# Memory scores and residual products of a self attention in 64-row tiles

### What is the reference?

```python
q = (x @ Wq.T + bq).reshape(-1, TOTAL, K_DIM)          # 48 slots of 16
q = _ln(q, gq, bq_ln)
scores = jnp.einsum('bnd,nkd->bnk', q, key)            # 64 keys a slot
_, topi = jax.lax.top_k(flat, TOP_K)                   # the best 8
sc = jax.nn.softmax(flat + -1000000.0 * mask, axis=-1).reshape(scores.shape)
out = jnp.einsum('bnk,nkd->bnd', sc, value)            # value products
out = out + q @ Wres.T + bres                          # residual products
out = out @ Wmem.T + bmem
head_k, head_v, head_q = (out[:, :, :H], out[:, :, H:2 * H], out[:, :, 2 * H:])
```

### What does the change do?

A score product is cut in two by rows: rows 0 to 63 with the first 256 columns of the keys, rows 64 to 127 with the other 256, into two PSUM banks. The scores of two steps (both halves of the tokens) are made together, in every second tick, into one PSUM tile of 2 x 512, and leave it in one copy; the score tile in SBUF holds two such pairs. A residual product takes only the 64 rows that hold its pair of slots. In a C step all value products are made first, then all residual products, in an order that changes the row half from one to the next; slot pairs 0 and 1 lie in one bank and 2 and 3 in the other, and the copy of the value heads is made per bank.

```diff
@@ -353,7 +353,8 @@
         qs, ve, r, nw = (sc.sb(n, [P, NT, TOTAL]) for n in ("q_sum", "q_var", "q_rstd", "q_newton"))
         mx, d8 = sc.sb("top8", [P, 2, 8, 8]), sc.sb("top8_shifted", [P, 2, 8, 8])
         s8, r8, nb = (sc.sb(n, [P, 2, 8]) for n in ("sum8", "one_by_sum8", "minus_top"))
-        rep, e, em, sS = (sc.sb(n, [P, k, 8 * NK]) for n, k in (("chosen", 2), ("probs", 2), ("kept", 3), ("scores", 3)))
+        rep, e, em = (sc.sb(n, [P, k, 8 * NK]) for n, k in (("chosen", 2), ("probs", 2), ("kept", 3)))
+        sS = sc.sb("scores", [P, 2, NT, 8 * NK])
         wT = sc.sb("wT", [P, PR, S])
         hk, hq = sc.sb("hk", [P, H // 2, S]), sc.sb("hq", [P, H // 2, S])
         ex, at = sc.sb("ex", [P, 4 * S]), sc.sb("at", [P, 2, 8, P])
@@ -362,7 +363,7 @@
         stats, mv = sc.sb("stats", [P, 2, NT, 6]), sc.sb("mean_var", [P, 2, NT, 2])
         lve, rstd, mr = (sc.sb(n, [P, 2, NT]) for n in ("ln_ve", "ln_rstd", "ln_mean_rstd"))
         power = sc.sb("ln_power", [P, NT])
-        score = [sc.ps(f"score{i}") for i in range(2)]
+        score = sc.ps("score", (P, 2, 512))
         turn, single = sc.ps("turned"), sc.ps("single")
         double = [sc.ps(f"double{i}", (P, 1024)) for i in range(2)]
         (s_set, s_xT, s_xTs, s_q, s_qb, s_sq, s_qs, s_ve, s_lnq, s_r0, s_nw, s_r, s_qn, s_qTp, s_qT, s_sc, s_sS, s_mx, s_rep, s_d8, s_e8, s_s8, s_r8, s_nb, s_e, s_un, s_em,
@@ -534,12 +535,18 @@
         def tensor(pe):
             pe.wait_ge(s_set, 2)
 
-            def scores(n):
-                b, c, t = n // NS, n % NS // 2, n % 2
+            def scores(m):
+
+                b, c = m // QC, m % QC
                 pe.wait_ge(s_qT, 3 * b + c // 2 + 1)
-                if n >= 2:
-                    pe.wait_ge(s_sS, n - 1)
-                nc.tensor.matmul(score[n % 2][:, :], qT[:, b % 2, c, t * P:(t + 1) * P], kblk[:, c % 4, :], start=True, stop=True).then_inc(s_sc, 1)
+                if m >= 1:
+                    pe.wait_ge(s_sS, m)
+                for t in range(NT):
+                    for i in range(2):
+                        r = slice(64 * i, 64 * i + 64)
+                        ins = nc.tensor.matmul(score[:, i, S * t:S * t + S], qT[r, b % 2, c, t * P:(t + 1) * P], kblk[r, c % 4, S * i:S * i + S],
+                                               start=True, stop=True)
+                ins.then_inc(s_sc, 1)
 
             def turn_kept(n):
                 pe.wait_ge(s_em, n + 1)
@@ -554,16 +561,21 @@
                 o = double[seat[use][0]]
                 pe.wait_ge(s_wT, NS * b + 2 * c + 2)
                 free(pe, use)
-                for a in range(4):
+                cells = [(t, a) for t in range(NT) for a in (0, 2, 1, 3)] if c in (2, 3) else [(0, a) for a in (0, 2, 1, 3)]
+                for t, a in cells:
+                    tok = slice(t * P, (t + 1) * P)
                     if c in (2, 3):
-                        for t in range(NT):
-                            to, tok = slice(512 * t + a * P, 512 * t + (a + 1) * P), slice(t * P, (t + 1) * P)
-                            nc.tensor.matmul(o[:, to], wT[:, 4 * c + a, tok], vblk[:, 4 * c + a, :], start=True, stop=False)
-                            ins = nc.tensor.matmul(o[:, to], qT[:, b % 2, c, tok], wr[:, a, :], start=False, stop=True)
+                        to = slice(512 * (a // 2) + S * t + P * (a % 2), 512 * (a // 2) + S * t + P * (a % 2) + P)
+                        nc.tensor.matmul(o[:, to], wT[:, 4 * c + a, tok], vblk[:, 4 * c + a, :], start=(t == 0 and a % 2 == 0), stop=False)
                     else:
-                        to = slice(a * S, (a + 1) * S)
-                        nc.tensor.matmul(o[:, to], vblk[:, (4 * c + a) % 16, :], wT[:, 4 * c + a, :], start=True, stop=False)
-                        ins = nc.tensor.matmul(o[:, to], wr[:, a, :], qT[:, b % 2, c, :], start=False, stop=True)
+                        nc.tensor.matmul(o[:, a * S:(a + 1) * S], vblk[:, (4 * c + a) % 16, :], wT[:, 4 * c + a, :], start=(a % 2 == 0), stop=False)
+                for t, a in cells:
+                    r, tok = slice(64 * (a // 2), 64 * (a // 2) + 64), slice(t * P, (t + 1) * P)
+                    if c in (2, 3):
+                        to = slice(512 * (a // 2) + S * t + P * (a % 2), 512 * (a // 2) + S * t + P * (a % 2) + P)
+                        ins = nc.tensor.matmul(o[:, to], qT[r, b % 2, c, tok], wr[r, a, :], start=False, stop=(t == 1 and a % 2 == 1))
+                    else:
+                        ins = nc.tensor.matmul(o[:, a * S:(a + 1) * S], wr[r, a, :], qT[r, b % 2, c, :], start=False, stop=(a % 2 == 1))
                 ins.then_inc(s_C, 1)
 
             def pairs(use):
@@ -641,26 +653,27 @@
                     if use[0] == "C":
                         mixed(use)
                 if 0 <= T + 2 < NS * NB:
-                    scores(T + 2)
+                    if T % 2 == 0:
+                        scores((T + 2) // 2)
                 for use in order.get((T, "single"), ()):
                     alone(use)
 
         def scalar(act):
             nc.scalar.preload_act_table_set("natural_log_exp_and_others")
 
-            def copy_scores(n):
-                act.wait_ge(s_sc, n + 1)
-                if n >= 3:
-                    act.wait_ge(s_rep, n - 2)
-                    act.wait_ge(s_e, n - 2)
-                nc.scalar.copy(sS[:, n % 3, :], score[n % 2][:, :]).then_inc(s_sS, 1)
+            def copy_scores(m):
+                act.wait_ge(s_sc, m + 1)
+                if m >= 2:
+                    act.wait_ge(s_rep, 2 * m - 2)
+                    act.wait_ge(s_e, 2 * m - 2)
+                nc.scalar.copy(sS[:, m % 2, :, :].rearrange("p t (i k) -> p i t k", i=2), score[:, :, :].rearrange("p i (t k) -> p i t k", t=NT)).then_inc(s_sS, 1)
 
             def probs(n):
                 act.wait_ge(s_nb, n + 1)
                 if n >= 2:
                     act.wait_ge(s_un, n - 1)
                 for k in range(8):
-                    ins = nc.scalar.activation(e[:, n % 2, k * NK:(k + 1) * NK], sS[:, n % 3, k * NK:(k + 1) * NK], ACT.Exp,
+                    ins = nc.scalar.activation(e[:, n % 2, k * NK:(k + 1) * NK], sS[:, n // 2 % 2, n % 2, k * NK:(k + 1) * NK], ACT.Exp,
                                                bias=nb[:, n % 2, k:k + 1], scale=1.0 / TINY)
                 ins.then_inc(s_e, 1)
 
@@ -691,7 +704,10 @@
                     if i in (2, 3):
                         if b >= 1:
                             act.wait_ge(s_AV, 4 * (b - 1) + 2 * (i - 2) + 2)
-                        nc.scalar.copy(v[:, :, 8 * (i - 2):8 * (i - 2) + 8, 0:DH], o[:, :].rearrange("p (t h e) -> p t h e", t=NT, e=DH)).then_inc(s_v, 1)
+                        for k in range(2):
+                            ins = nc.scalar.copy(v[:, :, 8 * (i - 2) + 4 * k:8 * (i - 2) + 4 * k + 4, 0:DH],
+                                                 o[:, 512 * k:512 * k + 512].rearrange("p (t h e) -> p t h e", t=NT, e=DH))
+                        ins.then_inc(s_v, 1)
                     else:
                         if hh(b, i) > 1:
                             act.wait_ge(s_hh, hh(b, i) - 1)
@@ -733,7 +749,8 @@
                 if (b := block_at(T, -12)) is not None:
                     rstd_q(b)
                 if 0 <= T + 1 < NS * NB:
-                    copy_scores(T + 1)
+                    if T % 2 == 1:
+                        copy_scores((T + 1) // 2)
                 if 0 <= T - 1 < NS * NB:
                     top_probs(T - 1)
                     probs(T - 1)
@@ -747,12 +764,12 @@
         def vector(dve):
 
             def tops(n):
-                dve.wait_ge(s_sS, n + 1)
+                dve.wait_ge(s_sS, n // 2 + 1)
                 if n >= 2:
                     dve.wait_ge(s_nb, n - 1)
                     dve.wait_ge(s_d8, n - 1)
                 for k in range(8):
-                    ins = nc.vector.max(mx[:, n % 2, k, :], sS[:, n % 3, k * NK:(k + 1) * NK])
+                    ins = nc.vector.max(mx[:, n % 2, k, :], sS[:, n // 2 % 2, n % 2, k * NK:(k + 1) * NK])
                 ins.then_inc(s_mx, 1)
 
             def replace(n):
@@ -760,7 +777,7 @@
                 if n >= 2:
                     dve.wait_ge(s_un, n - 1)
                 for k in range(8):
-                    ins = nc.vector.match_replace(rep[:, n % 2, k * NK:(k + 1) * NK], mx[:, n % 2, k, :], sS[:, n % 3, k * NK:(k + 1) * NK], 1.0)
+                    ins = nc.vector.match_replace(rep[:, n % 2, k * NK:(k + 1) * NK], mx[:, n % 2, k, :], sS[:, n // 2 % 2, n % 2, k * NK:(k + 1) * NK], 1.0)
                 ins.then_inc(s_rep, 1)
 
             def sum_tops(n):
```

### What did one profiled run look like?

One profiled execution on the slowest core, in us unless ns is written; L12 is line 12 of the kernel. 1 busy time (PEld: TensorE's weight loads), 2 busy tenths in 40 slices (PEclk: granted clock), 3 DMA queues, 4 the chain that ended last, 5 costly groups with the idle time before them and its releaser, 6 DMA issues. The chain is left out here.

```text
span 5690.8 us, 113130 instructions
## 1 busy us (share of the span) xinstructions
PE 4883.2 (86%) x38113; PEld 3663.6 (64%) x38113; DVE 2957.1 (52%) x12817; ACT 2929.3 (51%) x6767; POOL 1850.3 (33%) x2230
## 2 busy tenths in 40 slices
PE   5899999996995999993899999879999985888794
PEld 3677777775553777772677777757776763455563
DVE  3766666673563344442244444447777772445224
ACT  1867777772663333330455555447777762444233
POOL 1666666663121344443122221102222220111343
PEclk6999999997997999996899999979999996999897
DMA  1000000000012111111588888622222222000224
GB/s 28 3 7 9 9 9 9 7 3 26 29 36 50 38 34 34 34 32 36 137 194 192 194 191 192 154 86 86 86 92 86 88 62 85 23 28 30 59 63 134
DMA packets 648520, 383.53 MB, mean 67 GB/s; under 512 B 276195, under 2 KB 633995, under 8 KB 647696
## 3 DMA queue, kind: packets, MB, share of 16 engines
q1 hardware_dynamic: 639088, 359.47, 24.6%
q0 software_dynamic: 8864, 16.83, 1.0%
HBM read 236.79 MB, written 141.19 MB: 66 GB/s over the span
## 5 line engine op out<-in xcount | busy, mean ns | idle before, releaser
L2559 ACT ACTIVATE xa_E<-xa_E,xa_neg_max 128x256 f32<-128x256 f32 x1024 | 436.8, 501 | 61.4 <-DVE xa_neg_max L2632 61.4
L2628 DVE CUSTOM_DVE_ANT_0 xa_E<-xa_scores,xa_mask 128x256 f32<-128x256 f32 x1024 | 373.1, 420 | 83.0 <-PE xa_scores L2493 83.0
L663 ACT ACTIVATE sa_probs<-sa_scores,sa_minus_top 128x64 f32<-128x64 f32 x1536 | 386.2, 342 | 0.2
L2145 ACT ACTIVATE sa_E<-sa_E,sa_top 128x256 f32<-128x256 f32 x512 | 218.3, 497 | 273.0 <-DVE sa_top L2215 273.0
L461 POOL TENSOR_TENSOR sa_kept<-sa_probs,sa_chosen 128x512 f32<-128x512 f32 x192 | 244.1, 1271 | 213.1 <-ACT sa_probs L663 203.4
L2481 PE MATMUL xa_turned<-xa_ident,xa_E 128*128 128x128 f32 x2048 | 293.2, 279 | 23.3 <-DVE xa_wT L2615 10.5
L1477 POOL TENSOR_TENSOR ff_act<-ff_act,ff_masks 128x512 f32<-128x512 f32 x128 | 162.2, 1267 | 452.8 <-DVE ff_act L1645 443.0
L1638 DVE TENSOR_TENSOR ff_gate_up_second<-ff_gate_up_first,ff_change 128x512 f32<-128x512 f32 x128 | 88.0, 687 | 410.0 <-PE ff_change L1534 344.3
L763 DVE MATCH_REPLACE8 sa_chosen<-sa_top,sa_scores 128x64 f32<-128x64 f32 x1536 | 300.8, 208 | 0.3 <-issue 0.2
L2493 PE MATMUL xa_scores<-xa_KM,xa_QT 32*128 32x256 f32 x2048 | 291.1, 401 | 2.1 <-DVE xa_max L2628 1.1
L2481 PEld LDWEIGHTS xa_turned<-xa_ident,xa_E 128*128 128x128 f32 x2048 | 226.1, 141 | 100.2 <-ACT xa_E L2559 74.9
(11 more groups left out here) (532 smaller groups left out, 13537.3 us busy)
## 6 DMA issues: line engine op xcount, KB each, us to landing
xa_mask<-in_mask_Bx16xSxS_ff_dram SPq DMA_DIRECT2D x256, 256.0 KB, 3.0
rpe_q_rows<-sa_rows_out SPq DMA_DIRECT2D x64, 512.0 KB, 3.8
rpe_k_rows<-sa_rows_out SPq DMA_DIRECT2D x64, 512.0 KB, 5.6
sa_sums<-rpe_sums SPq DMA_DIRECT2D x64, 512.0 KB, 4.9
sa_bq<-rpe_q_rows SPq DMA_DIRECT2D x192, 94.0 KB, 4.2
sa_bk<-rpe_k_rows SPq DMA_DIRECT2D x192, 94.0 KB, 4.2
rpe_sums<-sa_E SPq DMA_DIRECT2D x384, 47.0 KB, 2.1
ff_x<-act SPq DMA_DIRECT2D x48, 256.0 KB, 3.6
```

What stands on the lines that cost most here:

```text
L663: ins = nc.scalar.activation(e[:, n % 2, k * NK:(k + 1) * NK], sS[:, n % 3, k * NK:(k + 1) * NK], ACT.Exp, bias=nb[:, n % 2, k:k + 1], sca ...
L2145: ins = nc.scalar.activation(E[:, 4 * (m % 2) + a, t, :], E[:, 4 * (m % 2) + a, t, :], ACT.Exp, bias=top[:, m % 2, a, t:t + 1])
L2559: ins = nc.scalar.activation(e, e, ACT.Exp, bias=ntop[:, n % 4, i, t:t + 1], scale=1.0)
L2628: nc.vector.tensor_tensor_reduce(out=E[:, n % 6, t, :], in0=s_bank[n % 3][:, t * S:(t + 1) * S], in1=mask[:, g % 4, i, t, :], scale=1.0, s ...
```

### How long did it take before?

| | |
|---|---|
| time, median of 3 (lowest, highest) | 5675.16 us (5672.81, 5675.53) |
| the profiled execution's own time | 5692.5 us |
| its span | 5690.8 us |
| busy over the span: PE, DVE, ACT, POOL | 86%, 52%, 51%, 33% |
| in the stretch 200 to 800 us (600 us): PE, DVE, ACT, POOL | 566.69, 415.59, 434.16, 375.71 us |
| granted TensorE clock in that stretch | 0.95 |

### Faster or slower?

Run time went down by 0.68%.

The kernel with the change takes 5639.24 us (median of 4, 5635.06 to 5642.53), the kernel before on the same chip 5675.34 us: ratio 0.9932, 95% interval 0.9915 to 0.9949, some 36 us or 0.7%. Timed once more against the kernel before, on another occasion, the ratio was 0.9937 (0.9917 to 0.9958).

A forecast was written before the change was run, and what follows sets the result against it. TensorE was taken to bound the first self attention, with ScalarE nearly full in the product steps; of 9.6 us saved a sequence, 5 us were to count, 80 us in all, giving 5595 us, 8 times in 10 between 5530 and 5660.

The forecast's parts named there:

- TensorE limits the stage: First self attention: TensorE is the limit, 6.3 us a step and 76 us a sequence, products of a step back to back.
- two 64-row tiles run side by side: Score and residual products: halved columns save 0.43 us of scores a step and about 0.86 us per 256-column residual step.
- a forecast 9.6: TensorE's saving a sequence: 5.1 us of scores plus 4.5 us of residual products, 154 us over sixteen sequences.
- 5 us of the saving a sequence reach the end: First self attention: of 9.6 us saved a sequence, 5 us shorten the kernel, 80 us in all.
- its 4.2 us of waiting there: Six product steps: ScalarE, nearly full, waits 4.2 us a sequence for residual products; TensorE's gain beyond that lengthens its gap.
- the scores in the other six steps count whole, 2.6 us: Six steps of a sequence other than the product steps: all 2.6 us saved on scores shorten the sequence.

### Why was the prediction right in its direction and wrong in its size?

Forecast were 5595 us and 80 us gained; measured were 5639 us and 36 us, of which the trace finds 22 us in the stage that was changed (first stage 1382.3 to 1360.4 us, and 1360.0 us in a second trace).

**The main cause.** A sequence of the first self attention takes 76.77 us before and 75.04 us after. It consists of a first stretch in which TensorE never stops (from the second pair product, which opens right behind TensorE's one long gap, to the end of the projection, 43.44 us on average before, 41.59 after, as period less second stretch) and a second one whose length a chain through VectorE and GpSimd sets (from the end of the projection to the next second pair product, 33.33 us before, 33.45 after). Five of the six product steps (those in which TensorE makes the value and residual products) and three of the six pairs of scores lie in the second; there the change took away 4.7 us of TensorE's work (28.67 to 23.99 us), and the stretch did not get shorter. Shown by leaving out two GpSimd instructions of a layer norm, 2.55 us of work a sequence: with the change the second stretch fell to 30.2 us and the time to 0.9776 of the kernel before; without the change the second stretch fell to 30.1 us and the time to 0.9810. That alone is more than the whole change brought.

**That TensorE limits the stage: half right.** It was read from products standing back to back, but being busy all the time does not make an engine the limit of every stretch. Before the change TensorE filled the product steps and then still stood 4.40 us at their end; what was saved in them could only become more standing (in the stretch 4.7 us before, 9.5 us after).

**That two 64-row tiles run side by side: right, a little oversized.** Of a product step with 256 columns 0.56 to 0.66 us were saved (3.45 us before; 2.79 us, 546.54 to 549.33, to 2.89 after) where 0.86 were forecast, of a value-head step (128 columns) 0.69 us (3.57 to 2.88) where 0.5 were, of a pair of scores 0.66 to 0.76 us where 0.86 were. In all about 8 us a sequence (4 x 0.6 + 2 x 0.69 + 6 x 0.7) of a forecast 9.6.

The Trainium skill, "TensorEngine Tiling (Array Packing)", under Theoretical Speedup, gives up to twice the speed for a small dimension of at most 64; the trace's 1.73 to 0.97 us for eight residual passes, 1.8 times, agrees with it as a bound. Under Key Properties it says that a change of the tiling mode drains the engine; the traces fit it: from the start of eight value passes to what follows it is 1.82 us where a 64-row group follows (546.54 to 548.36) and 1.73 us where full rows follow (625.42 to 627.15 with the scores alone in tiles).

**That 5 us of the saving a sequence reach the end: the step that failed.** The prediction took ScalarE for the limit of the product steps and its 4.2 us of waiting there for room that a faster TensorE could fill; it read TensorE's long gap as a wait for VectorE and through it for ScalarE. A sequence became 1.73 us shorter. ScalarE was not the limit: with one of its eight exponentials a step left out (0.25 us each) the second stretch stayed at 33.35 us and the time at 0.9942 of the kernel before (0.9932 and 0.9937 with the change). Its waiting was not room either; it moved to a wait for GpSimd (4.0 to 18.6 us in 500 us). Through VectorE the gap leads to GpSimd. The rows that would have told it were in the trace of the kernel before (start us, duration us, engine, line, operation, and in brackets the wait ahead of it):

```profile
506.68 1.27 POOL L529 TENSOR_TENSOR sa_z<-sa_y,sa_x 128x512 f32<-128x512 f32 x1
```

```profile
507.98 0.76 DVE L824 BATCH_NORM_STATS2 sa_stats<-sa_z 128x6 f32<-128x256 f32 x2 [3.22 <-POOL sa_z L529]
...
513.70 1.21 DVE L806 TENSOR_TENSOR sa_hq<-sa_ex,sa_double 128x1024 f32<-128x1024 f32 x1
```

VectorE's statistics stand 3.22 us for GpSimd's `z` once a sequence, GpSimd runs without a wait for some 22 us in front of that (485.75 to 507.95), and VectorE's emptying of the last product tile behind it (513.70 to 514.91, with no wait in between) is what the long gap of TensorE waits for. With gain and bias left out of the change the 3.22 us became 0.65. GpSimd is busy only 63% of the time from 200 to 800 us (375.71 of 600 us), which hid it.

The Trainium skill, "Perfetto Trace Analysis", under Optimization Strategies, says that when the matmul engine is idle waiting for others, the engines that block the critical path are to be optimized. The trace agrees: 2.55 us less of GpSimd's work a sequence shortened the stretch by 3.2 us, and the kernel before by 108 us.

**That the scores in the other six steps count whole, 2.6 us: right in kind, too large.** With the scores alone in tiles a sequence became 1.51 us shorter (76.77 to 75.26). With the whole change the first stretch, which has three pairs of scores and one product step in it, lost 1.85 us on average. At the full clock the same work is worth 2.28 us (39.52 to 37.24 us, the kernels without the two GpSimd instructions). A part goes to the low clock behind the gap: the kernel before came out of it some 9.6 and 7.3 us behind the restart in turn (its sequences take 77.4 and 76.1 us in turn), the change some 9.2 us in the sequence looked at, and none of its sequences is a short one (74.8 to 75.1 us). The residual products alone gave nothing: their one step in the first stretch, with the scores behind it, saved 0.46 us (473.96 to 478.27 before, 477.29 to 481.14 with them alone), but behind the gap ahead of that step the low clock lasted some 10.3 us, and the query product, partly at the low clock, took 0.34 us longer (2.65 to 2.99 us).

**What stays open.** The stage is 22 us shorter and the time 36 us. The last stage, which the change does not touch, took 978.3 us in the trace of before and 949 to 969 us in the seven others; two traces of the same changed kernel differ by 20 us there. The trace of the kernel before is of an execution of 5692.5 us, where the kernel's medians are 5675 to 5685 us, so its 978.3 us are likely a long case (not shown). Whether the remaining 14 us are this scatter or something that the kernel before alone has, single traces do not tell; the two ratios put the gain at 29 to 48 and at 24 to 47 us. With the residual products alone in tiles the kernel timed 10 us faster (0.9982) with a first stage of the same length, so a difference of that size need not come out of the stage.

### What carries over to other kernels?

In a loop over several engines, cut the period where the busiest engine starts again after its gap and where its result is handed over, and sum each part by itself: what was saved here in the part that ends in a wait for another engine was worth nothing. Follow that wait back to the first engine that has no wait of its own, however low its average load; here it was GpSimd with a layer norm, and 2.55 us of its work a sequence, left out of the kernel before, were worth 108 us where some 8 us of TensorE's brought 36 us. About half of the 108 us (3.6 of 6.9 us a sequence) came through TensorE's clock, which mostly stayed up behind the shorter gap.

### What did the runs show of the hardware?

A gap of 4.0 to 4.4 us cost TensorE about as much again by the low clock behind it. With the change the first stretch took 41.59 us behind such a gap, and 37.24 us with the same TensorE instructions behind one of 0.7 us, with two GpSimd instructions of a layer norm left out and the clock at its higher level throughout; in the kernel before it took 44.10 and 42.77 us in turn, and 39.52 us behind a gap of 1.1 us with the same two left out. So how long the low level lasts behind an equal gap is not constant. Nor did a short gap always keep the clock up: of 24 sequences with gaps of 0.7 to 1.5 us it fell in four, with a first stretch of 40.5 us (the change) or 42.8 us (before).

Two 64-row tiles reach 1.8 times the speed of full rows for 256 columns (1.73 to 0.97 us for eight passes) where another group of such tiles follows, and 1.6 times where full rows follow (1.07 us, 481.04 to 482.11), also where weights are loaded for every product.
